# Four-layer graph network: one by-source scatter per group in the relational attention, 52 moved to other stages

### What is the reference?

```python
edge_index = jnp.stack([src, dst])                    # 100000 edges, sorted by dst
h = jnp.maximum(_layernorm(x), 0.0)
x = x + _L0_gnn_ref(h, ...)      # two neighbour means: segment_sum(x[src], dst) / deg, twice
h = jnp.maximum(_layernorm(x), 0.0)
x = x + _L1_gnn_ref(h, W, attn_src, attn_dst, edge_index, edge_type_8)
#   relational attention: 8 relations, 8 heads of 32; softmax of the scores over each dst
h = jnp.maximum(_layernorm(x), 0.0)
x = x + _L2_gnn_ref(h, edge_index, edge_type_11, weight, bias, alpha)
#   out  = segment_sum(w * support[col], row)         # by source
#   out += segment_sum(w * support[row], col)         # by destination
h = jnp.maximum(_layernorm(x), 0.0)
x = x + _L3_gnn_ref(h, src, dst, ...)                 # attention with 2 heads of 64
```

### What does the change do?

`SHARE` goes from 2 to 1, so each of the 52 groups of `l1a` issues one scatter. The 52 others go into `ASIDE`: `g0` and `g1` get 14 each (they had none), `e0` 1 more, `s0p` and `s1p` 4 more each, `l1x` 7, `l1f` 4, `l1a` (behind its last group) 5, and `l1p` 1 fewer. The number of scatters stays 782.

```diff
-SHARE = 2
-ASIDE = {"e0": 20, "s0p": 100, "s1p": 100, "l1x": 8, "l1f": 10, "l1p": 316, "l1a": 36, "l1d": 20, "l2p": 68}
+SHARE = 1
+ASIDE = {"g0": 14, "e0": 21, "s0p": 104, "g1": 14, "s1p": 104, "l1x": 15, "l1f": 14, "l1p": 315, "l1a": 41, "l1d": 20, "l2p": 68}
```

### What does the profiler show before the change?

One profiled execution on the slowest core, in us unless ns is written; L12 is line 12 of the kernel. 1 busy time (PEld: TensorE's weight loads), 2 busy tenths in 40 slices (PEclk: granted clock), 3 DMA queues, 4 the chain that ended last, 5 costly groups with the idle time before them and its releaser, 6 DMA issues. The chain is left out here.

```text
span 8866.0 us, 120465 instructions
## 1 busy us (share of the span) xinstructions
PE 4677.3 (53%) x20876; PEld 3495.9 (39%) x20877; DVE 3641.1 (41%) x12035; ACT 1700.9 (19%) x5287; POOL 6442.7 (73%) x6615
## 2 busy tenths in 40 slices
PE   0000056655655666796666664555555555555555
PEld 0000045544544445443444443444444444455454
DVE  7884055555522222433665655222222222233333
ACT  1000000000200000122555552000000000144445
POOL 5777777776677776676777776777777777477775
PEclk9999976687777667898888887777777777755556
DMA  1001044455455555235665662333343333655555
GB/s 53 2 2 40 3 152 153 154 155 136 152 181 177 180 178 147 73 136 192 186 191 184 192 178 80 110 104 104 104 104 104 104 104 104 159 159 160 160 159 130
DMA packets 506487, 1140.45 MB, mean 129 GB/s; under 512 B 155110, under 2 KB 271588, under 8 KB 485988
## 3 DMA queue, kind: packets, MB, share of 16 engines
q0 software_dynamic: 276352, 607.67, 26.2%
q1 hardware_dynamic: 229732, 528.15, 17.0%
HBM read 931.21 MB, written 190.62 MB: 127 GB/s over the span
## 5 line engine op out<-in xcount | busy, mean ns | idle before, releaser
L659 POOL DMA_INDIRECT g_rows<-h,g_idx x1664 | 1626.3, 977 | 540.2 <-issue 506.2
L659 POOL DMA_INDIRECT l2d_rows<-support,l2d_idx x1664 | 1595.9, 959 | 512.1 <-issue 505.6
L741 PE MATMUL g_part<-g_rows,g_hot 128*128 128x257 f32 (+1 forms) x3328 | 1251.8, 557 | 865.3 <-DMA g_rows<-h,g_idx 861.7
L741 PE MATMUL l2d_part<-l2d_rows,l2d_hot 128*128 128x256 f32 x3328 | 1208.2, 541 | 900.4 <-DMA l2d_rows<-support,l2d_idx 899.9
L741 PEld LDWEIGHTS g_part<-g_rows,g_hot 128*128 128x128 f32 x3328 | 952.8, 294 | 1131.9 <-issue 915.6
L741 PEld LDWEIGHTS l2d_part<-l2d_rows,l2d_hot 128*128 128x128 f32 x3328 | 922.9, 284 | 1185.4 <-issue 981.8
L1266 POOL DMA_INDIRECT k_x<-l_rows,l3a_idx x832 | 797.4, 958 | 333.2 <-issue 239.2
L229 POOL DMA_INDIRECT rec_dst<-so_rec_ring,so_addr_ring x781 | 789.0, 1010 | 311.8 <-issue 238.4
L1266 POOL DMA_INDIRECT k_x<-l_rows,l1a_idx x832 | 815.5, 980 | 265.0 <-issue 236.8
L1393 PE MATMUL l1a_part<-k_x,l1a_hot 128*128 128x264 f32 x1664 | 589.7, 477 | 326.8 <-ACTq L1307 143.1
L1393 PE MATMUL l3a_part<-k_x,l3a_hot 128*128 128x130 f32 x1664 | 543.9, 475 | 223.1 <-ACTq L1307 124.6
(11 more groups left out here) (430 smaller groups left out, 7507.4 us busy)
## 6 DMA issues: line engine op xcount, KB each, us to landing
g_keyrow<-edge_keys SPq DMA_DIRECT2D x104, 512.0 KB, 4.0
hot<-g_hot SPq DMA_DIRECT2D x104, 512.0 KB
l1a_hot<-hot SPq DMA_DIRECT2D x52, 1024.0 KB
l3a_hot<-hot SPq DMA_DIRECT2D x52, 1024.0 KB
l_rows<-l1p_out SPq DMA_DIRECT2D x49, 1056.0 KB
g_rows<-h,g_idx POOLq DMA_INDIRECT x1664
hotb<-g_hotb SPq DMA_DIRECT2D x104, 256.0 KB
l1a_local_row<-edge_locals SPq DMA_DIRECT2D x52, 512.0 KB
```

The lines of the kernel that those rows point to most:

```text
L659: pool.indirect_dma_start(out=rows[:, j, u, 0:width], out_offset=None, in_=table, in_offset=bass.IndirectOffsetOnAxis(ap=idx[:, j, u:u + 1 ...
L741: nc.tensor.matmul(flat(part[:, bass.ds((buckets[u] + n * NB) % RUNS, 1), 0:cols]), hot[:, j, u, :], rows[:, j, u, 0:cols], start=False, s ...
```

### How fast was the old version?

| | |
|---|---|
| median of 3 runs | 8872.95 us |
| profiled execution, own time | 8867.77 us |
| its span | 8866.0 us |
| GpSimd (POOL) busy | 6442.7 us, 73% |
| TensorE (PE) busy | 4677.3 us, 53% |
| VectorE (DVE) busy | 3641.1 us, 41% |
| ScalarE (ACT) busy | 1700.9 us, 19% |
| TensorE clock granted, mean | 0.765 |
| software DMA queue | 276352 packets, 607.67 MB, 26.2% of 16 engines' span |
| by-source scatters in `l1a`'s groups | 104, busy 106.4 us |

### What was expected?

GpSimd's issuing was taken to set the pace of the relational attention. 61 us gained there less 9 for the new places made 52 us, 8873 - 52 = 8821 us, range 8802 to 8846.

### Faster or slower?

Change in run time: -0.43%.

| | before | after |
|---|---|---|
| median | 8869.52 us (5 runs) | 8830.67 us (5 runs, 8827.42 to 8832.45) |
| ratio | | 0.9957, 95% interval 0.9946 to 0.9969 |
| span of the profiled execution | 8866.0 us | 8825.6 us |
| first to last gather of the relational attention | 4099.2 to 5316.2, 1217.0 us | 4120.1 to 5272.9, 1152.8 us |

The kernel is 39 us faster. The attention gains more than that, and the stages ahead of it lose part of it.

A forecast was written before the change was run, and what follows sets the result against it.

The forecast's parts named there:

- The gain, forecast as 61 us: Relational attention: 52 scatters taken out save 69 us of GpSimd's issuing, less 8 us allowed as loss, 61 us gained.
- uneven slack: Relational attention: VectorE waits 2.2 us a group, the change shortens a group by 1.33; unevenness loses 8 us.
- The price of the new places, forecast as 8 to 9 us: All stages receiving the 52 moved scatters, about 1.27 us apart: they cost 8 to 9 us in all.
- I allow 2 us for each: Ends of both neighbour sums: 14 scatters behind the last gather may land after the stage's end, 2 us each.
- a queue that lags by 15 us: Neighbour sums' end: last gather starts at 2188.0, its rows are summed only from 2203.9, so scatters may land late.
- Mainly where GpSimd already ends last: The rest, +19 scatters in five short stages and -1 in the table stage, costs 4 us.
- The attention's tail, "0 to 1 us": Behind the attention's last group: five more scatters, 6.4 us, nearly fit before the last copy, costing 0 to 1 us.
- The strongest way to a slower kernel: Attention gains nothing, 28 scatters of the neighbour sums stand exposed, 36 us: 8909 us; slower by over 0.2% had 0.02.

### Why was the prediction right in its range and wrong in one term?

**Main cause of the 39 us.** GpSimd's issuing sets the length of a group in the relational attention, and one scatter of 1.33 us per group went out of it. That attention, from its first gather to the next stage, fell from 1275.7 to 1216.0 us, 59.7 us less; the stages ahead of it, which took most of the scatters, grew by 20.9 us. With one scatter per group alone, and the 52 in the stage that makes the tables, the attention gained 63.1 us and that stage lost 63.2, and the whole kernel did not change (ratio 1.0000, 0.9990 to 1.0009). With index fills of GpSimd, which move no data, in the freed slot, the attention lost all it had gained and more (stream of gathers 1267 us, 1153 without them, 1217 before), so it was the slot and not the traffic.

**The gain, forecast as 61 us: right, with 64.2 measured.** 69 us of issuing were to be saved and 8 lost to uneven slack. The scatters in the groups cost 63.9 us less, and the stream of gathers got 64.2 us shorter. The 5 us missing from the 69 were not lost to slack: without the one wait for the first list, 14.0 and 14.8 us, which both kernels have, a scatter cost 1.33 us before and 1.41 after. VectorE's wait for gathered rows, the slack named in the forecast, fell from 103.8 to 38.9 us and did not run out.

**The price of the new places, forecast as 8 to 9 us: the step that failed.** It was 25.4 us, the 20.9 of the stages ahead of the attention and 4.5 in the attention's own tail. In three parts:

- *"I allow 2 us for each" of the two neighbour sums.* They took 3.4 and 6.9 us more. The forecast counted 18 us of issuing against a window that fits it, and feared that the scatters' data would land late in a queue that lags by 15 us. Fourteen scatters take longer to issue than that lag, 17.6 us: GpSimd had passed the wait for their landing 1.3 us behind the last issue, ahead of the stage's last copy. What it did not see was GpSimd's drain at the stage's end, 6.4 us. Before, this instruction ran hidden behind the last gathers; now it starts only when the scatters have landed. The next stage stands 5.9 and 6.1 us behind the last copy's start instead of 1.2, 9.5 us in the two stages. With seven scatters instead of fourteen behind each, that distance was 2.3 and 1.9 us. With a drain added right behind the last scatter, the drain at the end of the second neighbour sum took 0.041 us and the next stage stood 7.5 us behind the last issue instead of 8.5. The remainder is within what the second sum does by itself: with no scatter in it, it took 1091.9 us in one kernel and 1094.3 in another.
- *"Mainly where GpSimd already ends last", 4 us for the short stages and projections.* They took 10.6 us. The two projections took 3.8 and 4.3 us for four scatters each, the stage that arranges the edges (`e0`) 1.7 for one, the folding stage (`l1f`) 2.4 for four, the transposing stage (`l1x`) 0.1 for seven, and the table stage gave 1.6 back for one. Only the transposing stage had room for its share. In the projections the scatters and their drain (8.2 us with 100, 8.5 with 104) were the last thing in the stage already, so there was nothing to hide behind. The forecast also counted one scatter too few: the five short stages get 20, not 19. Fourteen scatters behind each neighbour sum and four more in each projection, with two scatters per group left in the attention and none in its tail, made the kernel 19 us slower (ratio 1.0019, 1.0009 to 1.0028).
- *The attention's tail, "0 to 1 us".* It took 4.5 us: from the last gather to the next stage it is 63.2 us instead of 58.7. The last copy there ends nearly as long behind the last gather as before (57.7 us before, 58.5 after); the 41 scatters with their drain of 6.3 us end 4 us later than it.

Together the gain of 64.2 us, the price of 25.4 and 1.6 us less behind the attention make the 40.4 us between the two spans. The forecast had 61 - 9 = 52: the price was 16 us too low, and a gain 3 us too low and the 1.6 us took part of that back. By chance the forecast time is nearer than the forecast gain: it starts from 8873 us, and five runs put the kernel before at 8869.5, so 8821 is 10 us from the 8830.7 measured (8802 to 8846 was the range), while the saving was 13 us smaller than forecast.

**The strongest way to a slower kernel** was that rows or other engines, not GpSimd, hold the group's length, with 28 scatters exposed at 36 us. The first half did not happen. Of the second, 10 us came true, and not as issuing, which ended ahead of the last copy in both sums, but as the drain behind it.

**Issuing and landing.** The Trainium skill's page "Perfetto Trace Analysis", section "DMA Instruction — SWDGE (GPSIMD)", says that the record of a DMA that GpSimd issues ends when the last descriptor is written, not when the data have moved. The trace agrees: in the second neighbour sum the last scatter's record ends at 3492.9 us, and the drain behind the wait for its landing starts at 3494.2. The forecast took that into account, and it was the smaller part of the distance; the drain behind it, 6.4 us, was the larger.

### What carries over to other kernels?

Work taken from the engine that sets a loop's pace comes back nearly in full (64 of 69 us here) if no other engine's slack runs out: compare the cost of the removed instruction per turn with the mean wait of the next engine for that one (1.33 against 2.2 us here). Where the work is put back, ask which engine ends the stage last, and count what comes behind the work on its own queue, the landing and the drain, not only the issuing: behind fourteen scatters these took 7.7 us here. A drain started right behind the last issue, in front of the wait for landing, ended such a stage 1.1 us sooner; whether the whole kernel gains by it the times leave open (8823.9 against 8830.7 us).

### What did the runs show of the hardware that was not expected?

- GpSimd's drain grows with the scatters issued ahead of it: 0.71 us with 8, 1.28 with 15, 2.42 with 29, 8.22 with 100 and 8.54 with 104, which is 0.054 us and 0.0816 us for each, to 0.01 us. In the table stage it does not go on growing: 7.32 us with 315, 7.40 with 316 and 2.42 with 368. These three fit the same line if the count starts again after every 113 scatters, which leaves 89, 90 and 29 (7.32, 7.40 and 2.42 us). That is worked out from three readings; no run tested it, and what it comes from stays open.
- Behind a long stream of gathers the drain took 5.85 us with 7 scatters and 6.42 with 14, 5.2 us above that line in both, as of 64 more. That the gathers are counted in was not tested.
- A drain dispatched right behind the issues overlaps the landing (6.4 us from the last issue to its end), and a second one behind it costs 0.04 us.
- Two index fills of 0.61 us each, with waits on their own semaphore, lengthened GpSimd's turn by 2.2 us, of which only 1.4 are in the fills' own row. The rest is a start of the next gather 1.15 us behind the second fill, where it is 0.30 us behind a scatter.
